# Layer norm with exp(-0.5 ln), the last 42 rows of the second feed-forward product side by side, new merge orders, and keys projected ahead of the biases

**Profiler page.** How to read it: one execution, slowest core, us unless ns; L and a number is a source line. 1 busy time by engine, 2 the same in 40 slices (tenths; PEclk the granted TensorE clock), 3 DMA queues, 4 the chain that set the end, 5 groups by cost and what they waited for, 6 DMA issues and landing times.

```text
span 3707.0 us, 58546 instructions
## 1 busy us (share of the span) xinstructions
PE 3590.9 (97%) x20454; PEld 2440.8 (66%) x20454; DVE 2667.5 (72%) x7188; ACT 2229.4 (60%) x5085; POOL 765.6 (21%) x882
## 2 busy tenths in 40 slices
PE   5899999999999999999999999999999999999987
PEld 3566666666666666666666666666666666666665
DVE  3577777777777777777777777777777777777654
ACT  1366666666665666665665665665665665665653
POOL 1122222212222212222112222112222212222101
PEclk7799999999999999999999999999999999999999
DMA  5111111101111100111100111100111101111000
GB/s 147 24 33 16 30 29 30 30 17 14 30 30 30 29 19 12 30 30 30 29 20 12 29 30 29 29 20 14 27 30 29 30 20 15 26 30 24 7 6 9
DMA packets 104609, 99.34 MB, mean 27 GB/s; under 512 B 15277, under 2 KB 103041, under 8 KB 104321
## 3 DMA queue, kind: packets, MB, share of 16 engines
q1 hardware_dynamic: 100888, 90.10, 14.2%
q10 hardware_dynamic: 3432, 5.50, 0.5%
HBM read 35.80 MB, written 8.39 MB: 12 GB/s over the span
## 4 chain that ended last, share of the span: by engine, by line
PE 91%; DVE 4%; ACT 2%; issue 1%; DMA 1%; POOL 0%; SPq 0%; ACTq 0%; DVEq 0%; POOLq 0%
PE ps L1081 15%; PE ps L981 12%; PE ps L1094 9%; PE ps L1057 6%; PE ps L995 6%; PE ps L1048 5%; PE ps L1028 5%; PE ps L1037 4%; PE ps L896 3%; PE ps L886 3%; PE ps L1015 3%; PE ps L839 3%; PE ps L868 3%; PE ps L849 3%; PE ps L921 2%; PE ps L831 2%
## 5 line engine op out<-in xcount | busy, mean ns | idle before, releaser
L613 POOL TENSOR_TENSOR inv<-ssq_f,minus_half 128x16 f32<-128x16 f32 x128 | 419.7, 3279 | 908.5 <-DVE ssq_f L1309 908.5
L1081 PE MATMUL ps<-feed_area,w_s 128*128 128x256 f32 x2560 | 592.2, 382 | 6.1 <-DVE feed_area L1373 5.2
L730 ACT ACTIVATE attn_area<-attn_area,f_nb,inv 128x128 f32<-128x128 f32 (+1 forms) x1024 | 546.4, 537 | 11.3 <-DVE f_nb L1337 9.9
L1081 PEld LDWEIGHTS ps<-feed_area,w_s 128*128 128x128 f32 x2560 | 480.9, 191 | 105.9 <-issue 29.3
L1246 DVE TENSOR_REDUCE c_mx<-ps 128x2 f32<-128x512 f32 x512 | 349.2, 688 | 159.1 <-PE ps L868 155.3
L683 ACT ACTIVATE cond_area<-ps 128x512 f32<-128x512 f32 x512 | 293.5, 594 | 199.8 <-PE ps L886 198.7
L752 ACT ACTIVATE feed_area<-ps,b_s 128x256 f32<-128x256 f32 x320 | 150.8, 472 | 392.0 <-PE ps L1081 360.8
L1094 PE MATMUL ps<-feed_area,w_s 128*128 128x256 f32 x1536 | 358.2, 383 | 10.5 <-DVE feed_area L1383 10.5
L1333 DVE CUSTOM_DVE_ANT_0 attn_area<-ps,cst 128x128 f32<-128x128 f32 (+1 forms) x1024 | 303.7, 352 | 74.7 <-issue 72.6
L451 DVE COPY attn_area<-ps 128x384 f32<-128x384 f32 x256 | 142.1, 555 | 270.7 <-PE ps L1037 270.7
L1094 PEld LDWEIGHTS ps<-feed_area,w_s 128*128 128x128 f32 x1536 | 283.3, 191 | 59.7 <-DVE feed_area L1383 23.1
(11 more groups left out here) (157 smaller groups left out, 6423.5 us busy)
## 6 DMA issues: line engine op xcount, KB each, us to landing
cond_area<-cond_area SPq DMA_DIRECT2D x384, 128.0 KB, 4.7
res_rows<-in_x SPq DMA_DIRECT2D x32, 256.0 KB, 2.8
out<-res_rows SPq DMA_DIRECT2D x32, 256.0 KB, 2.1
x_rows<-in_x SPq DMA_DIRECT2D x31, 256.0 KB, 2.8
f_rows<-in_fside_BxSxS SPq DMA_DIRECT2D x31, 256.0 KB, 3.2
cond_area<-cond_area SPq DMA_DIRECT2D x128, 6.0 KB
wqkv_s<-in_L_ffn_wqkv ACTq DMA_DIRECT2D x1, 1536.0 KB
wqkv_s<-in_L_ffn_wqkv SPq DMA_DIRECT2D x1, 1536.0 KB
```

Of the source, the lines that this page charges most:

```text
L613: nc.gpsimd.tensor_tensor(inv[:, l, t, :], ssq_f[:, l, t, :], minus_half[:, :], ALU.pow).then_inc(SL[l]["inv_norm"], 1)
L730: nc.scalar.activation(soft[:, h % SOFT, lo:hi], soft[:, h % SOFT, lo:hi], ACT.Exp, bias=f_nb[:, l, q, h:h + 1], scale=inv[:, l, q, h:h + ...
L1081: last = mm(ps[:, N0 + f % 2, c * N:(c + 1) * N], w1_s[:, l, k, lo:lo + P], hn[:, k, :], start=(k == 0), stop=(k == KD - 1))
```

**Starting point.**

| what | value |
|---|---|
| time, median of 3 runs | 3706.06 us (3704.27 to 3706.34) |
| profiled execution: time, span | 3709.22 us, 3707.0 us |
| TensorE matmul busy | 3590.9 us (97%), 20454 instructions |
| VectorE, ScalarE, GpSimd busy | 2667.5, 2229.4, 765.6 us |
| second product (L1094), TensorE | 1536 instructions, 358.2 us busy |
| reciprocal of the layer norm (L1371), VectorE | 64 of 1742 ns, 111.5 us |
| square root (L744), ScalarE | 64 of 473 ns, 30.3 us |
| table loads, ScalarE (L730, L744, L752, L683) | 93 + 64 + 64 + 30 of 1283 ns, 322 us |
| TensorE busy in 0 to 200 us | 147.4 us |
| TensorE busy in 200 to 3400 us | 3172.3 us |
| TensorE busy in 3400 us to the end | 271.2 us |
| share of TensorE in the chain that ended last | 91% |

**Reference program.**

```
q, k, v = (query @ Wq + bq), (key @ Wk + bk), (value @ Wv + bv)      # conditioning, 16 heads of 16
cond = softmax(q k^T / 4, with own key) v @ Wo + bo
for l in range(2):
    h = shift_token(x)
    q, k, v = split(h @ wqkv[l]); q, k = rotary_xpos(l2norm(q) * qs, l2norm(k) * ks)
    x = x + local_attention(q, k, v) @ wo[l]                         # 8 heads of 64, window 128
    h = shift_token(x)
    h = (h - mean(h)) / sqrt(var(h) + 1e-05) * ln_g + ln_b
    a, g = split(h @ w1[l] + b1[l])                                  # 2 x 682 columns
    x = x + (a * gelu(g)) @ w2[l] + b2[l]                            # w2 is 682 x 256
out = x_in + x
```

**Change tried.**

- The scale of the layer norm is made on ScalarE as Exp(-0.5 * Ln(var + eps)), two activations in place of a Sqrt there and a reciprocal on VectorE.
- The tables of ScalarE are loaded by hand: one for Gelu before the first hidden tile, one for Exp (with Ln) after the last.
- The last 42 rows of w2 lie twice, for output columns 0 to 127 in partitions 0 to 41 and for columns 128 to 255 in partitions 64 to 105. VectorE writes the last hidden tile in both places, which is one more operation for each layer and sequence. TensorE does five full matmuls for output 0, five for output 1, and then two matmuls of 64 rows, one for each output.
- All the merge orders, and where the passes cut the streams, are new.
- At the start TensorE projects the keys ahead of the keys' bias product. The key parts are placed before the mask row, without a wait for all biases. The weights of layer 1 are loaded from ScalarE's queue once the parts are placed, those of layer 0 ahead of the first key part.

```diff
-    PE=((57, 24, 27, 1),
+    PE=((57, 24, 27, 1),          # the strings of all engines are new
...
-    DVE=((56, 22, 27, 1),
+    DVE=((55, 21, 26, 1),
...
-    Activation=((56, 24, 26, 0),
+    Activation=((54, 24, 26, 0),
...
-    Pool=((57, 10, 22, 0),
+    Pool=((56, 8, 17, 0),
...
-            eng.dma_start(w2_s[0:HREST, l, HFULL], w2[l, HFULL * P:HID]).then_inc(layers_loaded, 16)
+            for m, lo in enumerate((0, GREST)):
+                eng.dma_start(w2_s[lo:lo + HREST, l, HFULL, m * P:(m + 1) * P],
+                              w2[l, HFULL * P:HID, m * P:(m + 1) * P]).then_inc(layers_loaded, 16)
...
-            load(raw[:, :, D:2 * D], wk.rearrange("(k p) n -> p k n", p=P), key_loaded)
+            load(raw[:, :, D:2 * D], wk.rearrange("(k p) n -> p k n", p=P), wk_loaded)
...
+                place(cKT, "ck_placed", "key_high", 1, 0, seq, (0, 1, 5))
+                place(cKT, "ck_placed", "key_mid", 1, 1, seq, (2, 3))
+                if seq == 0:
+                    sp.wait_ge(setup_done, 1)
                 sp.dma_start(cKT[PACK - 1:PACK, :, :], key_mask[seq:seq + 1, :].rearrange("p (a t) -> p a t", a=1)
                              .broadcast_to([1, CH, N])).then_inc(S["ck_placed"], 16)
-                place(cKT, "ck_placed", "key_high", 1, 0, seq, (0, 1, 5))
-                place(cKT, "ck_placed", "key_mid", 1, 1, seq, (2, 3))
...
             sp.wait_ge(setup_pool, 14)
-            sp.wait_ge(setup_done, 1)
             place_parts(0)
             load_maxima(0)
-            load_layer(sp, 1)
             load_residual(0)
...
-            act.wait_ge(setup_pool, 10)
-            nc.scalar.activation(spare[:, 1, 2:3], ln_eps[:, :], ACT.Exp).then_inc(setup_act, 1)
-            act.wait_ge(key_loaded, 16 * KEY_LOADS)
-            load_layer(act, 0)
             def key_biased():
+                act.wait_ge(setup_pool, 10)
+                load_layer(act, 0)
                 act.wait_ge(setup_wide, 7)
...
+            def parts_placed():
+                act.wait_ge(S["ck_placed"], upto(0, "ck_placed", PER["ck_placed"]))
+                act.wait_ge(S["cq_placed"], upto(0, "cq_placed", PER["cq_placed"]))
+                load_layer(act, 1)
+
+            tables = {"Exp": "natural_log_exp_and_others", "Gelu": "gelu_and_others"}
+
+            def use(table):
+                nc.scalar.preload_act_table_set(tables[table])
+
+            use("Exp")
...
-                    nc.scalar.activation(std_s, ps[:, N0 + 1, 0:N], ACT.Sqrt, bias=ln_eps[:, :]).then_inc(SL[l]["std"], 1)
+                    nc.scalar.activation(log_s, ps[:, N0 + 1, 0:N], ACT.Ln, bias=ln_eps[:, :]).then_inc(SL[l]["log"], 1)
+                    act.wait_ge(SL[l]["log"], upto(seq, "log", 1))
+                    nc.scalar.activation(rstd_s, log_s, ACT.Exp, scale=-0.5).then_inc(SL[l]["rstd"], 1)
...
+                    if f == 0:
+                        use("Gelu")
...
+                        use("Exp")
...
-            def key_bias_product():
+            def key_permuted():
+                pe.wait_ge(setup_wide, 2)
+
+            def other_products():
                 pe.wait_ge(setup_wide, 4)
                 bias_product(0, D, 0)
-
-            def other_products():
                 pe.wait_ge(setup_wide, 5)
...
-                    for f in range(HK):
-                        if m == 0 and f in (0, HFULL):
-
-                            pe.wait_ge(SL[l]["geglu"], upto(seq, "geglu", HFULL if f == 0 else HK))
-                        last = mm(ps[:, N0 + m, 0:N], w2_s[:, l, f, m * P:(m + 1) * P],
-                                  hid[:, f, :], start=(f == 0), stop=(f == HK - 1))
-                    last.then_inc(SL[l]["w2_out"], 1)
+                    pe.wait_ge(SL[l]["geglu"], upto(seq, "geglu", HFULL if m == 0 else HK + 1))
+                    for f in range(HFULL):
+                        mm(ps[:, N0 + m, 0:N], w2_s[:, l, f, m * P:(m + 1) * P], hid[:, f, :],
+                           start=(f == 0), stop=False)
+                    if m == KD - 1:
+
+                        for j in range(KD):
+                            r = GREST * j
+                            mm(ps[:, N0 + j, 0:N], w2_s[r:r + GREST, l, HFULL, j * P:(j + 1) * P],
+                               hid[r:r + GREST, HFULL, :], start=False, stop=True).then_inc(SL[l]["w2_out"], 1)
...
-            dve.wait_ge(key_loaded, 16 * KEY_LOADS)
-            widen(0)
+            dve.wait_ge(wk_loaded, 16)
             permute(1)

             def key_side():
+                dve.wait_ge(key_loaded, 16 * KEY_LOADS)
+                widen(0)
...
-                    dve.wait_ge(SL[l]["std"], upto(seq, "std", 1))
-                    V.reciprocal(rstd_s, std_s).then_inc(SL[l]["rstd"], 1)
...
-                    V.scalar_tensor_tensor(hid[0:rows, f, :], ps[0:rows, N0 + f % 2, at:at + N],
-                                           b1_s[0:rows, l, b_at:b_at + 1], gate[0:rows, f % 2, :],
-                                           op0=ALU.add, op1=ALU.mult).then_inc(SL[l]["geglu"], 1)
+                    for lo in (0,) if f < HFULL else (0, GREST):
+                        V.scalar_tensor_tensor(hid[lo:lo + rows, f, :], ps[0:rows, N0 + f % 2, at:at + N],
+                                               b1_s[0:rows, l, b_at:b_at + 1], gate[0:rows, f % 2, :],
+                                               op0=ALU.add, op1=ALU.mult).then_inc(SL[l]["geglu"], 1)
```

More of the change, by code:

```diff
@@ L125 @@
     PE=((57, 24, 27, 1),
-        "SSARASNSSASASARSARSAANARRNNSAANNAANAASAARASSSRANAAASASSSANSAASSAARSARAANARRASRNAASRASSARNARRNASSAASA"
-        "ARSSSAASSRASAANNSNNNSSNSSAASSARSAASSARSRNRARSRANSA"),
-    DVE=((56, 22, 27, 1),
-        "SRRRRAASASSASSASAANSARNARSRARNANSSNAAAAAASANNAASSSSAAAASAARASSSSAASNRRNARRRRARNAAAASSNASASAASAAAASAS"
-        "SSAASASRAANNSANNASNAARNSAARSSSSRSRSRSRSSNRNNAASNSS"),
-    Activation=((56, 24, 26, 0),
-        "NASASSAAARSASANSAAARNNRAAAASARSSANRAANSNNSAASAASSSRSSASASSASSAARNAARSNARAARNRAASRANARASASSAAARSASAAS"
-        "RSSRARSSANANNRNNRNSNSSSSNAAASSSSNAASAARASARSSRRRAS"),
-    Pool=((57, 10, 22, 0),
-        "RRSSSSRRRRSSRSSRRRRNNNAARRNARANNNSSSSRANSASSSAASASSRRRRNNAAAAAAASSSSASAASSSASSSSSSSSSSSSSSSSSSSSSARR"
-        "AAAAANNNRRNNAAAAAAARNNAAANNANANAAAAAAAAAAAAAAAAAAA"),
+        "NASRASAASSASSRANRSRSARASNASNARSASSANARAASNAASSSSNASAASSAANRAANARSARARSAARNAAARAANSAARRSASNRASSASANRN"
+        "SSSSNSAANNASSSSNRNARSSSASASANASASAARAASANRASRRARAS"),
+    DVE=((55, 21, 26, 1),
+        "RRRRASAAASSNAASASSSSASARSRANNRRSSSAAAANAASASSSNASSNAASAANAASSRRSAANARRRARRNSAAARRAANAAASAANSASSSAASN"
+        "ASAAAASAAAAAAANAASNNSASSSNSSNSRSRRRNSSSNRSRSNNRSSA"),
+    Activation=((54, 24, 26, 0),
+        "AANANAASASASARSASARSSANNRARARAAAAASSSAANSSSSSNNSSSSAASNARRRAAANARRARSSANSAAAARANAAARSANASAARSSNNAASS"
+        "SRSSNASNSNNNRRASSRSSNNRSAASSASSASAASASAAARASARSRRR"),
+    Pool=((56, 8, 17, 0),
+        "SSSRSRSSSSRRRRRSRNRSSSSRRNNSNANSSSSSNAANASNRAAASSSSRRRRSARANANRRAAAAARAAAAAAAARAAAARNRNNSNSSSSRSSSSS"
+        "SSSSSSSSSNSSSNNAAAASAAAANNANAAAAAAAAAANAAAAAAAAAAA"),
 )
@@ L140 @@
     PE=(
-        "AAAAAAAAAAAAAAAAAAAAAAAAAAAAAAAAAAAAAAAAAAAAAAAAAAAAAAAAAARARRAAARRSARARASAARRRRAARAAAAASAASAAAAAAAA"
-        "ASAAAAAAAAAAASSAAASAAAASSSSAAASAAAASSASSSSSSASSASANARAANAARSAARRRNRARRSANARARANARAANAANARAANSAAANASA"
-        "NASSSASAASAARASSSAASAAASASASSRAARRASARSSASAASRAASRASAAARASRARRASRNASA"),
+        "AAAAAAAAAAAAAAAAAAAAAAAAAAAAAAAAAAAAAAAAAAAAAAAAAAAAAAAAAARARRARARARRAASSAARRRRAAARAAAAASAAAAASSAAAA"
+        "AAASAASAAASAAAAAAASSSSASAAAASSASSAASAAAASSSASASASANARARARARRNARARAAANRSNNAARANNARANRAAANARAASAASAANA"
@@ L144 @@
+        "AAAAASAARAASRSARSASSARSARSAAASSAASAAASSSARSSSRSSAASSAAARASARARNSRARAS"),
     DVE=(
-        "AARARAAAAAAAAAAAAAAAAASAAAAAAAAAAAAAAAAAAAAAAAAAAAAAASAAAAAAAAAARAAARARRRARRARAAAAAAAARARSAAAAAAAAAA"
-        "AARAAAAASAASARASAAAAASASAAAAAASSASSSSSSSSASASAASSSASNAAAAAANRARRRRNASAAAARNNASARARRRARNAANAANAAASNAS"
-        "SRSSNAAASAASSAAAASAAASSSASASAAAAASAASASAAAASRSRRAAASSSRRRRARSAASNS"),
+        "SSAAAAAAAAAAAAAAAAAAAAAAAAAAAAAAAAAAAAAAARRAAAAAAAAAAAAAAAAAAAAARAAAARRRRARAARRAAARRRAAAAASAARAAAASA"
@@ L148 @@
+        "AAASASAAAAAAAASSSASSAAAAAAAAASSSSSSASSAAAAASASASAASSASNSAARAANRRAAARRANRARNARNRRRRNAAANNAAAAAAAASAAN"
+        "AAAAANAAAASSASSSSSAAAAASAAASAAAAASSSSSSSSSRSSSSSARRARARAARAAANR"),
     Activation=(
-        "AAAAAAAAAAAAAAAAAAAAAAAAAAAAAAAAAAAAAAAAAAAAAAAAAAAAAAAAAARAARRRRAAAARRARRRRAAAAAARAASAASSAAAAAAAAAA"
-        "AAAAAAAAAAAASASAASSAASAASSAASASAAASSSSSAASSSSASANASRAANRAAAAARSRRSRRNRRAAAAAAASANNANRRANRNANAAAASAAS"
-        "ASSNSAAAAASASASAASASRAASASSSSARARASAASSSRRASAAARSAAASARARSRAARARSR"),
+        "AAAAAAAAAAAAAAAAAAAAAAAAAAAAAAAAAAAAAAAAAAAAAAAAAAAAAAAAAARAARAARARRARRAARRAASAASARRAAARAAAAASAAAAAA"
@@ L152 @@
+        "SAAAASSASAAAASAASAAASSSAAASASSASSAASSAASAASAASASAARAAAAARSRRNNRARRARANAANARANNNSNRNNAAAARAAAARAAASAA"
+        "AAAASARAASSSAASRAASASSARARARSSAAAASSSSSASASSSSSRAAAAARRAARRRSSSR"),
     Pool=(
```

(50 more changed lines are left out.)

**Predicted.** TensorE was taken to bound the kernel, so only its work or idle time at the ends counts. The terms 17 (pair) + 6 (waits) + 4 (start) gave 27 us less: 3679 us, range 3660 to 3693.

**Outcome.** The edit saved 1.3% of the run time.

The kernel after takes 3656.83 us (median of 3, 3654.82 to 3656.94) against 3706.06 us: ratio 0.9869, interval 0.9855 to 0.9883, or 49 us less. The prediction was 3679 us with a range of 3660 to 3693 us, so the direction was right and the gain is almost twice the one forecast, outside the range.

What follows compares the result with a forecast made beforehand.

Steps and rivals of the forecast that it cites:

- 17 us for the pair of 64-row matmuls: Second product on TensorE: pairing the padded rest saves 14 to 20 us over 64 layer passes, taken as 17.
- 6 us for waits: TensorE's waits and idle time, some 26 us over 3200: less helper work and new orders take back 6 us.
- 4 us for the start: Start, placing of parts from 28.56 to 45 us: keys placed sooner, queries and shared DMA remain; 4 us gained.
- nothing for the tail: End of the run: the tail was left even, with no gain or loss counted.
- 124 fewer: ScalarE's table loads: some 124 fewer of 1283 ns, about 160 us off TensorE's path, which only loosens waits.
- the lower bound: Padded rest of the second product: only the middle two of its four instructions overlap, saving 0.22 us.
- The ratio: 0.64, from paired 64-row score matmuls (0.86 against 1.34 us), applied to the second product's rest: 0.90 to 0.57 us.
- The other side: Start and drain: new orders make idle there grow by half, some 44 us against 17 gained, 3733 us; slower at 0.04.

**Why the prediction had the direction right and the size wrong.**

**What bounds the kernel.** The prediction said that TensorE bounds it and that only work or idle time taken off TensorE can count. That holds: busy 991.9 us in a thousand before, 995.1 us after, at the full clock.

**The main cause.** The prediction priced the parts one by one: 17 us for the pair of 64-row matmuls, 6 us for waits, 4 us for the start, nothing for the tail. What happened is that new merge orders and the layer norm without Sqrt work only together. With the old second product but the new orders and the new layer norm the kernel took 3665.0 us, 41 us of the 49. With the new orders alone it took 3818.3 us, 112 us more than before. With all of the change but the old orders it took 3710.3 us, and with the pair alone 3712.1 us, so the new norm brought nothing in the old orders. Two steps failed. The term of 6 us for waiting, "with less work on both helpers and new orders", measured 28 us in the 29 steady passes (3217.1 us before, 3189.2 us with everything but the pair). The tail, left even without a reason, gave 14 us. Together they are the 41 us, to about 1 us; the price of the pair was near (17 us, against 13.7 us in the steady passes and 8 us in the times), and the start gave none of its 4 us.

**Why the orders need the new norm.** Putting Sqrt and reciprocal back in the kernel after gave 3794.0 us, 137 us more; putting only the reciprocal back gave 3676.2 us, 19 us more. The other 118 us belong to Sqrt and its table loads of 1283 ns, together with the loads placed by hand, which that run left out too. Sqrt stands between two groups of Exp in the old order of ScalarE as well as in the new, so it costs two loads in both; what differs is what waits behind it. In the old order nothing that counted did: without Sqrt the loads fell from 252 to 129 and the kernel still took 3710.3 us. With the new orders alone the softmax close behind it was late, VectorE waited 2.10 us for that, and TensorE waited 58 us in all, over 29 sequences, for the key parts, which VectorE reads out of a PSUM bank next. The new order also breaks up the Gelu steps with Exp steps, which takes about as many loads as Sqrt had: 375 with Sqrt, 251 without. The prediction treated table loads as a total that lies off the path and counted 124 fewer (159 us, of which the 64 extra Exp take back some 30); the total stayed at 251 against 252. The Trainium skill says of the sets, in "ScalarE: Activation LUTs", section "Table sets: the hidden batching unit", that exp and sqrt are in different sets and that ln and exp share one. The traces agree: each of the 64 Sqrt of the kernel before has a load of its own, and none stands at L757 or L759 of the kernel after, where Ln and Exp of the norm are.

**Where the 41 us lie.** For each TensorE instruction I took the distance to the next and compared it with the shortest that the same kind of neighbours show in any run; what is more than 8 ns above that is a wait. By this working such waits add up to 4.10 us a sequence before and 3.12 us in the kernel after without the pair, and the pass shrank by as much, from 110.93 to 109.95 us. The prediction counted idle time only, 8.1 us in a thousand or 0.9 us a sequence, and took a quarter of it. Idle time as shown fell by 0.36 us a sequence; the other 0.6 us are parts of waits that the modelled ends of matmuls cover. Gone are 0.52 us ahead of layer 1's second product, 0.24 us ahead of layer 0's first turn of queries, 0.22 us ahead of its output projection, 0.21 us ahead of the row transposes and 0.18 us within layer 1's hidden tiles; new is one of 0.46 us ahead of layer 1's last turn of keys. The rest is the drain: from the last steady pass to the end it took 221.0 us before and 206.5 us after, and all but about 1 us of that is there without the pair as well. With the new orders alone, old norm and all, it took 213.8 us, so about half of that gain needs nothing but the orders.

**The pair.** The prediction put the four padded matmuls at 0.90 us and scaled them by 0.64, what pairs of 64 rows bring in the attention scores: 0.57 us for the pair and 0.32 us saved, with 0.22 us as the lower bound. The trace has 0.63 us, and step by step 0.23 us net for each layer pass, next to the lower bound. The lower bound was right by luck: it let only the middle two of the four overlap, and in the trace all four do, two by two. The four full matmuls cost 0.86 us, as each takes 0.216 us once the change to the 64-column matmuls behind them is taken out of the 2.69 us. The ratio failed because the loss comes once for a group of 64-row matmuls, not once for each instruction: eight score instructions take 0.86 us where half of their columns one by one would take 0.65 us, and the four of the pair take 0.63 us where half would be 0.43 us, so both lose 0.2 us. The Trainium skill says in "TensorE: Matmul & The Clock Gate", section "Part 3: Packing small matmuls — row/col tiling", that matmuls in distinct row groups start about 4 ns apart; here the two row groups of the pair start 6 to 7 ns apart, so the trace nearly agrees. The second instruction of each follows 313 to 314 ns later. Whether the saving reaches the end depends on the order. With everything but the pair the kernel took 3665.0 us, 8 us more than with it, and the 29 steady passes 13.7 us more. Added to the old kernel alone, the pair gave 3712.1 us: in the trace VectorE's second write of the hidden tile delays the reduction that frees a PSUM bank, and TensorE waits 0.21 us for it.

**The start.** The prediction took 4 us because the keys could be placed sooner. The first scores did begin sooner, at 43.2 us instead of 45.0 us. These lines of the chain of the kernel after (start us, us) show how it was given back: the maxima of the first group, 2.04 us by DMA before, took 5.84 us.

```profile
34.79 8.34 DMA cond_area<-cond_area
...
48.87 5.84 DMA cond_area<-cond_area
```

The windows of 40 to 60 us show what they shared the DMA engines with, first before, with 20 GB/s:

```profile
40.00:60.00 20.00, 11.56 (x44) 3.23 (x44) 8.99 (x17) 3.73 (x7) 2.42 (x12) 0.50 0.20 20
```

and after, with 220 GB/s, the weights of layer 1, which are now asked for as soon as the parts are placed:

```profile
40.00:60.00 20.00, 9.81 (x37) 2.89 (x38) 8.26 (x15) 2.66 (x6) 1.61 (x8) 0.50 0.66 220
```

All five kernels with the new start show it: the maxima take 5.70 to 5.84 us at 212 to 224 GB/s in this window, against 2.02 to 2.04 us at 16 to 25 GB/s in the three with the old start. The steady part began 1.7 us later than before, so the 4 us forecast here were not there. A single trace is a weak witness for so little, as the five kernels with the new start began theirs anywhere from 265.9 to 270.7 us. No run moved the load of layer 1 alone, so the collision is read and not tested.

**The other side.** The way to a slower kernel that the prediction named, orders that start and drain worse, did not come: the start was 1.7 us longer and the drain 14.5 us shorter. The run with the new orders alone shows the danger that was missed: an order that does not fit the latencies cost 117 us in the steady passes, of which the drain gave 7 us back.

**What to carry to other kernels.**

A fixed merge order and the latencies of the steps that it merges are one thing: price them together, since one alone can cost more than both bring (the new orders alone 112 us slower, the new norm alone nothing, both 41 us faster here). On an engine with tables, ask not how many loads a change saves (123 fewer brought nothing in the old orders) but which load stands ahead of a step that others wait for. Where the bounding engine's idle time looks small, compare distances between instruction starts, because waits below the modelled end of a matmul (0.2 us here) do not show as idle time and were more than half of what the steady passes gave.

**What the runs showed of the hardware that was not expected.**

- A full 128x128 float32 matmul instruction of 256 columns takes 216 ns to its successor, but 309 ns where the successor uses at most 64 rows or 64 columns of the array (512 columns: 429 and 522 ns; the bf16 matmuls of 97 and 100 rows: 108 and 200 ns). So the change from a full to a smaller form costs 93 ns, in all eight kernels traced. The way back costs about as much: the last matmul of 64 rows and 256 columns takes 305 to 309 ns to its successor, the last of 32 array columns 309 ns.
- Two 64-row matmuls of 256 columns start 6 to 7 ns apart, but the next two follow only 313 to 314 ns after them, and what comes behind another 306 ns later, so a pair of float32 matmuls takes 0.63 us and not the 0.43 us of its columns.
- The second write of the last hidden tile on VectorE, 42 rows of 256 columns, delays the step behind it by 0.57 us, more than the 0.39 us from a write of 128 rows to the next one just ahead of it, although it has a third of the rows.
